# Attention score units of one head in four slots per key block, with small work moved from VectorE to ScalarE and GpSimd

**Trace summary.** One profiled execution on the slowest core, in us unless ns is written; L12 is line 12 of the kernel. 1 busy time (PEld: TensorE's weight loads), 2 busy tenths in 40 slices (PEclk: granted clock), 3 DMA queues, 4 the chain that ended last, 5 costly groups with the idle time before them and its releaser, 6 DMA issues. The chain is left out here.

```text
span 2012.8 us, 36657 instructions
## 1 busy us (share of the span) xinstructions
PE 1689.1 (84%) x11472; PEld 1042.3 (52%) x11473; DVE 1163.8 (58%) x1727; ACT 855.0 (42%) x1616; POOL 320.9 (16%) x512
## 2 busy tenths in 40 slices
PE   4449899999998898838699568999999999999946
PEld 3326466666665787723489534444444444444415
DVE  4641222222222577473455277998898999999813
ACT  2212122222222331313344116777777777777740
POOL 0031121221221443001432101111111111111100
PEclk9999899999999999868799859999999999999978
DMA  4152011111111221207543333444334544444126
GB/s 150 42 182 82 29 44 44 47 44 44 47 44 61 63 63 45 75 17 278 198 158 115 94 66 64 85 81 75 72 73 84 85 77 73 71 83 87 26 61 211
DMA packets 108935, 168.02 MB, mean 83 GB/s; under 512 B 22852, under 2 KB 69956, under 8 KB 108460
## 3 DMA queue, kind: packets, MB, share of 16 engines
q1 hardware_dynamic: 98284, 137.87, 26.5%
q0 software_dynamic: 10560, 28.85, 6.1%
HBM read 119.59 MB, written 46.55 MB: 83 GB/s over the span
## 5 line engine op out<-in xcount | busy, mean ns | idle before, releaser
L1404 ACT ACTIVATE prob<-ps_attn 128x512 f32<-128x512 f32 x1024 | 555.9, 595 | 253.7 <-PE ps_attn L1348 182.9
L1430 DVE TENSOR_REDUCE top<-ps_attn 128x2 f32<-128x1024 f32 x512 | 601.3, 1220 | 91.8 <-PE ps_attn L1324 63.4
L1341 PE MATMUL ps_attn<-q_stack,k_stack 54*128 54x512 f32 (+3 forms) x1408 | 260.6, 411 | 42.6 <-ACT prob L1404 12.7
L1341 PEld LDWEIGHTS ps_attn<-q_stack,k_stack 54*128 54x128 f32 x1408 | 118.6, 186 | 311.6 <-ACT prob L1404 269.3
L1361 PE MATMUL ps_attn<-prob,v_stage 128*32 128x512 f32 x2048 | 274.3, 608 | 0.2 <-ACT prob L1404 0.2
L1317 PE MATMUL ps_attn<-k_stack,q_stack 52*128 52x512 f32 (+3 forms) x1408 | 217.1, 385 | 45.0 <-DMA tri_by_key<-in_tri_by_key 33.9
L999 DVE TENSOR_TENSOR hidden<-silu,ps_routed 128x512 f32<-128x512 f32 x72 | 49.5, 688 | 214.6 <-PE ps_routed L927 214.6
L1317 PEld LDWEIGHTS ps_attn<-k_stack,q_stack 52*128 52x128 f32 x1408 | 129.9, 194 | 67.7 <-DMA tri_by_key<-in_tri_by_key 34.4
L927 PE MATMUL ps_routed<-wg,rows_t 128*128 x288 | 137.5, 601 | 0.9 <-ACT rows_t L966 0.5
L936 PE MATMUL ps_routed<-wd,hidden_t 128*128 x576 | 136.2, 380 | 1.0 <-DVE hidden_t L1004 1.0
L927 PE MATMUL ps_routed<-wu,rows_t 128*128 x288 | 136.6, 597 | 0.0
(11 more groups left out here) (220 smaller groups left out, 2505.8 us busy)
## 6 DMA issues: line engine op xcount, KB each, us to landing
k_stack<-k_dram SPq DMA_DIRECT2D x192, 128.0 KB
y_rows_dram<-y_rows SPq DMA_DIRECT2D x72, 128.0 KB, 1.7
xn_rows_dram<-xn_stage SPq DMA_DIRECT2D x64, 128.0 KB, 1.7
wi_raw<-in_wi SPq DMA_DIRECT2D x8, 1024.0 KB, 5.2
wo_raw<-in_wo SPq DMA_DIRECT2D x8, 1024.0 KB, 7.6
q_dram<-qk_part SPq DMA_DIRECT2D x16, 512.0 KB, 4.0
k_dram<-qk_part SPq DMA_DIRECT2D x16, 512.0 KB, 4.7
q_stack<-q_dram SPq DMA_DIRECT2D x64, 128.0 KB
```

The lines of the kernel that those rows point to most:

```text
L1341: last = T.matmul(ps[:, banks[h], a - half * 512:b - half * 512], ks[s][tile, side, kb * P:(kb + 1) * P].bitcast(F22), qs[s][tile, a:b].bi ...
L1404: nc.scalar.activation(prob[kb % 2][:, c, :], ps[:, SCORE_BANKS[u % 3], :], ACT.Exp, scale=UNIT[c % 2]).then_inc(exp_ready, 1)
L1430: V.reduce_max(top[:, half, :, qb], ps[:, 2 * half:2 * half + 2, :], AX.X).then_inc(s1_read, 1)
```

**Timings so far.**

| | us or share |
|---|---|
| median of 3 runs | 2016.49 (2012.54 to 2016.52) |
| profiled execution | 2014.64, its span 2012.8 |
| PE busy in the span | 1689.1 (84%) |
| DVE busy | 1163.8 (58%) |
| ACT busy | 855.0 (42%) |
| POOL busy | 320.9 (16%) |
| 1500 to 1600 us, inside the attention, of 100 us | PE 93.84, DVE 90.31, ACT 74.92, POOL 11.00 |

**Task.**

```python
qkv = (x @ Wqkv + bqkv).reshape(B, L, 3, n_heads, head_dim)
q, k, v = (qkv[:, :, 0], qkv[:, :, 1], qkv[:, :, 2])
scores = jnp.einsum('bqhd,bkhd->bhqk', q, k) / math.sqrt(head_dim)
bias = -jnp.abs(pos[None, :] - pos[:, None]).astype(jnp.float32)
scores = scores + slopes[None, :, None, None] * bias[None, None]
probs = jax.nn.softmax(scores, axis=-1)
out = jnp.einsum('bhqk,bkhd->bqhd', probs, v).reshape(B, L, D)
return out @ Wout + bout
...
y = jnp.einsum('gtec,egch->gth', combine, expert_out)
...
x = x + _L1_attn_ref(...) + _L1_ffn_ref(...)
```

**Change tried.**

- The scores of a key block are done in four slots. In each, TensorE interleaves one head's key-by-key unit (rows of head h) with the other head's part of a query unit (rows of head 1-h). ScalarE is released after each slot instead of after both heads.
- The halves of the query units are reordered so that the units with a diagonal correction fall into the slots whose key unit has one too; a range that holds the columns after the diagonal comes first.
- LEAD goes from 8 to 10 units.
- The copy of the output bank goes from VectorE to ScalarE; the weighting and adding of the expert rows goes from VectorE (two fused operations per pair) to GpSimd (four operations per pair), whose gathers now run one pair ahead.
- `tri_by_key` is loaded once for all eight slopes instead of once per pair; the output and the sums of a head share one DRAM tensor, so that a pair has 4 stores instead of 8. The output projection reads that layout, with two loads per group instead of one.

```diff
-LEAD = 8
+LEAD = 10
...
-        tri_k = [m.sb(f"tri_by_key{s}", [P, 2, P], BF16) for s in range(RING)]
+        tri_k = m.sb("tri_by_key", [P, SLOPES, 2, P], BF16)
...
-        STACK_LOADS = 16 * 13
+        STACK_LOADS = 16 * 12
-        STORES = 16 * 8
-        TABLES = 16 * (1 + 2 * RING)
+        STORES = 16 * 4
+        TABLES = 16 * (2 + 2 * RING)
...
+            sp.dma_start(tri_k[:].rearrange("p h a q -> p (h a q)"), w["tri_by_key"]).then_inc(tables_loaded, 16)
...
-                sp.dma_start(tri_k[s][:].rearrange("p a q -> p (a q)"),
-                             w["tri_by_key"][bass.ds(slope_of(p), 1)].rearrange("o p q -> (o p) q")).then_inc(stack_loaded[s], 16)
...
-                        sp.dma_start(o_dram[bass.ds(p * 2 * HD + h * HD, HD), cols], osb[s % 2][at:at + HD, :]).then_inc(o_stored[s % 2], 16)
-                        sp.dma_start(s_dram[bass.ds(p * 2 + h, 1), cols], osb[s % 2][at + HD:at + HD + 1, :]).then_inc(o_stored[s % 2], 16)
+                        sp.dma_start(o_dram[bass.ds(p * 2 + h, 1), :, cols].rearrange("o r t -> (o r) t"), osb[s % 2][at:at + HD + 1, :]
+                                     ).then_inc(o_stored[s % 2], 16)
...
+            def add_expert_rows(t, s):
+                for k in range(2):
+                    pool.wait_ge(gathered[k][s], t // 2 * 16 + 16)
+                    nc.gpsimd.tensor_scalar(part[k][:], rows[k][s][:], route["gate"][:, column(t, k)], None, ALU.mult).then_inc(weighted, 1)
+                pool.wait_ge(weighted, 2 * t + 2)
+                nc.gpsimd.tensor_tensor(part[0][:], part[0][:], part[1][:], ALU.add).then_inc(first_added, 1)
+                pool.wait_ge(first_added, t + 1)
+                nc.gpsimd.tensor_tensor(X[:, bass.ds(t, 1), :].rearrange("p o d -> p (o d)"), X[:, bass.ds(t, 1), :].rearrange("p o d -> p (o d)"),
+                                        part[0][:], ALU.add).then_inc(rows_used, 1)
+                pool.wait_ge(rows_used, t + 1)
...
-                gather(p, s % 2)
+                if more:
+                    gather(p + 1, (s + 1) % 2)
+                add_expert_rows(p, s % 2)
...
+        def unit_of(u):
+
+            qb, n = u // 2, u % 2
+            kb = (qb - LEAD // 2) % QT
+            return qb, (qb // 4 + kb // 4 + n) % 2
...
-            return out
+            return out[::-1]
...
-            def first(p, s, u):
-
-                qb, half = u // 2, u % 2
-                pe.wait_ge(s1_read, reusable(p * UNITS + u))
-                for n, (side, a, b) in enumerate(first_ranges(qb, half)):
-                    for h in range(2):
-                        tile = head_rows(h, 0, FIRST_ROWS)
-                        last = T.matmul(ps[:, 2 * half + h, a - half * 512:b - half * 512], qs[s][tile, qb * P:(qb + 1) * P].bitcast(F22),
-                                        ks[s][tile, side, a:b].bitcast(F22), start=n == 0, stop=True, skip_group_check=True)
-                if half == qb // 4:
-                    for part_no in range(2):
-                        for h in range(2):
-                            tile = head_rows(h, 0, ROW_TILE)
-                            after = slice(part_no * ROW_TILE, P)
-                            last = T.matmul(ps[:, 2 * half + h, qb % 4 * P + after.start:qb % 4 * P + P], tri_q[tile, part_no, :],
-                                            tri_k[s][tile, part_no, after], start=False, stop=True, skip_group_check=True)
-                last.then_inc(s1_done, 1)
+            def query_major(p, u, h, step):
+
+                s, (qb, half) = p % RING, unit_of(u)
+                bank = ps[:, 2 * (u % 2) + h, :]
+                ranges, diagonal = first_ranges(qb, half), half == qb // 4
+                if step < len(ranges):
+                    side, a, b = ranges[step]
+                    tile = head_rows(h, 0, FIRST_ROWS)
+                    mm = T.matmul(bank[:, a - half * 512:b - half * 512], qs[s][tile, qb * P:(qb + 1) * P].bitcast(F22),
+                                  ks[s][tile, side, a:b].bitcast(F22), start=step == 0, stop=True, skip_group_check=True)
+                elif diagonal and step >= 2:
+                    tile = head_rows(h, 0, ROW_TILE)
+                    at, after = qb % 4 * P, slice((step - 2) * ROW_TILE, P)
+                    mm = T.matmul(bank[:, at + after.start:at + P], tri_q[tile, step - 2, :], tri_k[tile, slope_of(p), step - 2, after],
+                                  start=False, stop=True, skip_group_check=True)
+                if h == 0 and step == (3 if diagonal else len(ranges) - 1):
+                    mm.then_inc(s1_done, 1)
 
             def score_free(p, u):
 
                 before = u - 3 if u >= 3 else (-2, -1, -3)[u]
                 return p * SCORES + before + 1 + EXP_BASE
 
-            def second(p, s, kb, half):
-
-                u = (kb * 2 + half) * 2
-                banks = [SCORE_BANKS[(u + h) % 3] for h in range(2)]
-                pe.wait_ge(exp_ready, score_free(p, u + 1))
-                for n, (side, a, b) in enumerate(second_ranges(kb, half)):
-                    for h in range(2):
-                        tile = head_rows(h)
-                        last = T.matmul(ps[:, banks[h], a - half * 512:b - half * 512], ks[s][tile, side, kb * P:(kb + 1) * P].bitcast(F22),
-                                        qs[s][tile, a:b].bitcast(F22), start=n == 0, stop=True, skip_group_check=True)
-                if half == kb // 4:
-                    for part_no in range(2):
-                        for h in range(2):
-                            tile = head_rows(h, 0, ROW_TILE)
-                            before = slice(0, (part_no + 1) * ROW_TILE)
-                            last = T.matmul(ps[:, banks[h], kb % 4 * P:kb % 4 * P + before.stop], tri_k[s][tile, part_no, :],
-                                            tri_q[tile, part_no, before], start=False, stop=True, skip_group_check=True)
-                last.then_inc(s2_done, 1)
+            def key_major(p, u, step):
+
+                s, kb, half, h = p % RING, u // 4, u // 2 % 2, u % 2
+                bank = ps[:, SCORE_BANKS[u % 3], :]
+                ranges, diagonal = second_ranges(kb, half), half == kb // 4
+                if step < len(ranges):
+                    side, a, b = ranges[step]
+                    tile = head_rows(h)
+                    mm = T.matmul(bank[:, a - half * 512:b - half * 512], ks[s][tile, side, kb * P:(kb + 1) * P].bitcast(F22),
+                                  qs[s][tile, a:b].bitcast(F22), start=step == 0, stop=True, skip_group_check=True)
+                elif diagonal and step >= 2:
+                    tile = head_rows(h, 0, ROW_TILE)
+                    at, upto = kb % 4 * P, slice(0, (step - 1) * ROW_TILE)
+                    mm = T.matmul(bank[:, at:at + upto.stop], tri_k[tile, slope_of(p), step - 2, :], tri_q[tile, step - 2, upto],
+                                  start=False, stop=True, skip_group_check=True)
+                if step == (3 if diagonal else len(ranges) - 1):
+                    mm.then_inc(s2_done, 1)
+
+            def first(p, u):
+
+                pe.wait_ge(s1_read, reusable(p * UNITS + u))
+                for step in range(4):
+                    query_major(p, u, 1, step)
+                    query_major(p, u, 0, step)
...
-                second(p, s, kb, 0)
-                for d, u in ahead(kb, more):
-                    if u == 0:
-                        pe.wait_ge(stack_loaded[(p + d) % RING], ((p + d) // RING + 1) * STACK_LOADS)
-                    first(p + d, (p + d) % RING, u)
-                second(p, s, kb, 1)
+                units = ahead(kb, more)
+                for half in range(2):
+                    if units:
+                        d, u = units[half]
+                        if u == 0:
+                            pe.wait_ge(stack_loaded[(p + d) % RING], ((p + d) // RING + 1) * STACK_LOADS)
+                        pe.wait_ge(s1_read, reusable((p + d) * UNITS + u))
+                    for h in range(2):
+                        c = kb * 4 + half * 2 + h
+                        pe.wait_ge(exp_ready, score_free(p, c))
+                        for step in range(4):
+                            key_major(p, c, step)
+                            if units:
+                                query_major(p + d, u, 1 - h, step)
...
+            act.sem_inc(o_read, 1)
+
+            def keep_output(p):
+                act.wait_ge(pv_done, p * QT + QT + 2)
+                act.wait_ge(o_stored[p % 2], (p // 2) * STORES + STORES)
+                nc.scalar.copy(osb[p % 2][:], ps[:, 6, :]).then_inc(o_read, 1)
+
+            for p in range(PAIRS):
                 for kb in range(QT):
+                    if kb == 1 and p > 0:
+                        keep_output(p - 1)
                     for c in range(4):
                         u = kb * 4 + c
-                        if c % 2 == 0:
```

(109 more changed lines are left out.)

**Forecast.** VectorE, at 20.2 us per pair, was to become the floor. A pair falling from 22.9 to 20.9 us saves 31 x 2.0 = 62 us, less about 3 before the first pair: 1957 us, range 1925 to 1992.

**Effect.** The edit cost 6.7% of the run time.

The changed kernel takes 2150.26 us (2147.45 to 2150.6, 4 runs) against 2014.82 us: ratio 1.067, 95% interval 1.0651 to 1.0688, slower by 135 us. The profiled execution took 2150.01 us, its span is 2148.2 us; the granted clock over the span is 0.911, 0.941 before.

The account below looks back on a forecast made before the run.

Parts of the forecast that it names:

- Four stores and one table load fewer shorten the DMA queue ahead of the maxima, and the longer lead makes these earlier: 0.2 to 0.4 us per pair.: At the pair's boundary, where the maxima's DMA holds TensorE's weight load 1.15 us: earlier maxima save 0.2 to 0.4 us.
- VectorE loses 1.64 us of work per pair and becomes the floor, at 20.2 us.: In attention, VectorE's 21.9 us per pair falls to 20.2, above ScalarE's 18.9, and so bounds the pair.
- Single-head units let the exponential start about 0.3 us earlier and save 0.2 to 0.25 us per block.: In each key block's TensorE-ScalarE loop (2.81 us), the exponential waits for one head's scores: 1.6 to 2.0 us per pair.
- The slower case that was named: Mixed matmuls cost 0.1 us more in each of four slots: block 3.0, pair 24, kernel 2050 us; slower 0.08.

**Why the prediction was wrong.**

1957 us was forecast and 2150.26 measured, from 2014.82. The main cause is the store that joins 16 output rows and 1 row of sums. With 32 rows in the place of the 17 the changed kernel took 2045.0 us, and the kernel before with the 17-row stores alone, and the loads of the output projection that go with them, took 2169.03 us. A pair of heads took 22.9 us before and 27.0 in the changed kernel; 32-row stores take 3.2 us of that away (23.8 us), and starting GpSimd's additions later takes away 1.5 more (22.3 us).

- **Four stores and one table load fewer shorten the DMA queue ahead of the maxima, and the longer lead makes these earlier: 0.2 to 0.4 us per pair.** This step failed, in its sign. It counted issues and not how a transfer spreads. The 68 rows of the four 17-row stores went in single file, one every 0.08 us. Twelve to fifteen microseconds after these stores the DMA engines still moved 20 GB/s at 0.06 of sixteen engines; at that distance from 32-row stores the queue was at 0.02 and 4 GB/s. The issues weren't shortened either: the four took 4.06 us in the pair shown, four of 32 rows 2.12, and the eight of the kernel before 3.6 to 4.8. The maxima, queued behind, landed late: TensorE's weight load waited for them 3.3 us on average at a pair's boundary, 1.3 before. The prediction had read that wait and so knew that the maxima ended last; whatever sits ahead of them in the queue should have been priced first. The Trainium skill, DMA: Bandwidth & Descriptors, section "Why a DMA increments its semaphore by 16 and not by 1", says that a DMA issued this way uses the largest number of engines, up to 16, that divides the slowest dimension of source and destination: 16 for 32 rows, 1 for 17. The trace agrees, with 0.06 of sixteen engines busy. What the table load and the longer lead give by themselves was not tried.
- **The clock wasn't in the sum.** In the pair shown TensorE had almost no work for 4 us, and the granted clock was then 0.50 (1.2 GHz) for ten microseconds; the value matmuls took 1.93 instead of 1.06 us. Over the stretch from 1300 to 1800 us the clock was 0.90 to 0.93 in the place of 1.00.
- **VectorE loses 1.64 us of work per pair and becomes the floor, at 20.2 us.** The work did leave, but GpSimd's additions ran beside VectorE's negation of the maxima. In the kernel with 32-row stores its two-input steps of 0.17 us took 0.61 and 0.59 us, and the block with the negation took 4.04 us (1526.00 to 1530.04), against 3.18 with the additions later. Starting the additions later, with the 32-row stores, gave 2004.5 instead of 2045.0 us. VectorE was not the floor even then, at 87 us busy in 100, and a pair took 22.3 us where 20.9 was forecast. The Trainium skill, GPSIMD Engine Reference, section "1. Specifications", lists the SBUF interfaces as shared with VectorE, with contention for VectorE instructions that have two SBUF inputs; these steps agree.
- **Single-head units let the exponential start about 0.3 us earlier and save 0.2 to 0.25 us per block.** This term was mis-sized. In the changed kernel the exponential began 0.53 to 0.69 us after the first scores (five blocks, 1516 to 1528 us), before 0.61 to 0.77, and a block went from 2.80 to 2.88 us down to 2.71 to 2.76. In the kernel before with the slots alone the exponential began no earlier than without them (0.61 to 0.77 us), blocks took 2.79 to 2.84 us, and the time was 0.9988 of before (0.9975 to 1.0001). So even the small gain needs another part of the change, and which one was not tried. The likely reason is argued from the timeline alone: the first slot carries query matmuls too, the last slot still waits for the first exponential's bank (0.25 us), and the value matmuls still take 1.0 us.
- **The slower case that was named** (key and query matmuls overlap worse, 3.0 us per block) did not occur: blocks at full clock are not slower. The direction came out as in that case, by another mechanism.

With 32-row stores and later additions the rest of the change is worth 0.4% (0.9957, interval 0.994 to 0.9974), about 9 us of the 58 forecast. Part of the gain is given back in the output projection, which reads the joint layout: from its load of the sums to the end of the span it takes 69.0 us before (1943.8 to 2012.8) and 68.5 with the slots alone, which keep the old layout, and 72.4 to 78.6 us in the five kernels with the joint one (75.7 in the changed kernel, 78.6 with 32 rows and later additions). Why it is longer was not tried.

**What to carry to other kernels.**

Look at the number of rows of each DMA before counting DMAs: merging a 16-row and a 1-row store into one of 17 rows cost 105 us here, and padding it to 32 rows (2045.0 us) was as good as leaving two stores (2045.7). Where a wait for a DMA already ends a stage, price every transfer ahead of it in its queue, and add to the price of a gap what the granted clock shows behind it. Work moved to GpSimd was not free here: its additions ran beside VectorE steps with two tensor inputs for which TensorE waits. A wait that moved them by some microseconds was worth 40 us.

**What the runs showed of the hardware.**

- VectorE steps with two SBUF inputs lasted until the GpSimd addition beside them ended (0.61 and 0.59 us instead of 0.17); the step with one input between them kept its 0.17 us. The reductions, which read PSUM, kept their 1220 to 1221 ns, with GpSimd busy 27% of the time as with 12%.
- The rows of 17-row stores, 2 KB each, followed one another every 0.08 us in single file: 68 rows in 5.4 us, at 0.06 of sixteen engines.
- Issuing four 17-row stores took SyncE 4.06 us in the pair shown, where 4 KB rows of the next pair's loads were still moving, and four 32-row stores 2.12. At the end of the attention, with no loads issued ahead of them, the four took 1.26 us with 17 rows (at 1999.07 us) and 1.74 with 32 (at 1901.19 us). So 17 rows don't make the issue longer by themselves.
- With the weight load of TensorE's next slot waiting 1.81 us once per pair (no matmul for 0.90 us of it) the granted clock was 0.97 over 100 us; with that wait at 0.94 us it was 1.00.
